# Longer pixel tiles, and a residual added by accumulating DMAs, in a fused Haar wavelet block

### What is the reference?

```python
ll, lh, hl, hh = haar_dwt(x)                      # 80x80, from 2x2 cells
wav = concat([ll, lh, hl, hh], axis=1)            # 1024 channels
fused = relu(bn(conv1x1(wav, fusion_w)))          # 256 channels
sp_in = concat([mean_c(fused), max_c(fused)])     # 2 maps of 80x80
spatial = sigmoid(conv7x7(sp_in, sa_w)) * fused
ch_map = sigmoid(mlp(mean_hw(spatial)) + mlp(max_hw(spatial)))
projected = relu(bn(conv1x1(ch_map * spatial, proj_w)))   # 1024 channels
out = haar_idwt(projected) + x                    # 256 channels, 160x160
```

### Which lines change?

Tiles get 6 or 5 rows, 480 or 400 pixels, 14 to an image; the lag between the halves is 20 slots. The cells are written to `xout`, a ring of four buffers, an accumulating DMA issued by GpSimd adds x from DRAM to them, and SyncE stores them. To make room, `mx`, `sm` and `sigb` lose their second buffer, `junk`, `eye_pad` and `taps` lie in `relu`, the weights are staged in other tiles, and the MLP's weights are kept unpadded. The gates of a slot are made one in its middle and one at its end.

```diff
-ROWS = [5] * 16
+ROWS = [6, 6, 6, 6, 6, 5, 5] * 2
 EXTRA = 6
-        xre = sb("xre", [P, 2, CT, XPM])
+        xout = sb("xout", [P, 4, XPM])
-        cell = sb("cell", [P, XPM])
-        mx = sb("mx", [P, 2, PXM])
-        sm = sb("sm", [P, 2, PXM])
-        sigb = sb("sigb", [P, 2, CPX])
-        junk = sb("junk", [P, CPX], BF16)
+        mx = sb("mx", [P, PXM])
+        sm = sb("sm", [P, PXM])
+        sigb = sb("sigb", [P, CPX])
+        junk = relu[:, :, :].rearrange("p a b -> p (a b)").bitcast(BF16)[:, 0:CPX]
...
-        def residual(eng, ops, kc, i, hand, added):
-            ...
-            eng.wait_ge(xre_landed[kc % 2][i], 16 * (kc // 2 + 1))
-            eng.wait_ge(cell_ready, 2 * (g + 1))
-            x_part = xre[:, kc % 2, i, part_of]
-            ops.tensor_tensor(x_part, x_part, cell[:, part_of], ALU.add).then_inc(added, 1)
...
@@ sync: load_residual is gone
             def store(kc, i):
-                sp.wait_ge(added_v, 2 * kc + i + 1)
-                sp.wait_ge(added_p, 2 * kc + i + 1)
-                sp.dma_start(dram(out_v, kc, i), xre[:, kc % 2, i, 0:4 * px_of(kc)]
-                             ).then_inc(stored[kc % 2][i], 16)
+                g = 2 * kc + i
+                sp.wait_ge(x_added[g % 4], 16 * (g // 4 + 1))
+                sp.dma_start(dram(out_v, kc, i), xout[:, g % 4, 0:4 * px_of(kc)]).then_inc(stored[g % 4], 16)
+            def load_sig(s, c):
+                need(sp, mult_done, CT * (NCH * s.nb + c))
+                sp.dma_start(sigb[:, :], sig_dram[:, c * CPX:(c + 1) * CPX].to_broadcast([P, CPX])
+                             ).then_inc(sigb_landed, 16)
...
+                if s.phase in GATED:
+                    load_sig(s, GATED[s.phase][0])
                 if s.load_second:
                     load_x(s.k + 2, 0)
+                if s.c and not s.c_is_first:
+                    store(s.kc - 1, 0)
+                if s.phase in GATED:
+                    load_sig(s, GATED[s.phase][1])
+                if s.load_second:
+                    load_x(s.k + 2, 1)
                 if s.c and not s.c_is_first:
                     store(s.kc - 1, 1)
@@ gpsimd: residual is gone
+            def add_x(kc, i):
+                g = 2 * kc + i
+                gp.wait_ge(cell_ready, 2 * (g + 1))
+                nc.gpsimd.dma_start(xout[:, g % 4, 0:4 * px_of(kc)], dram(x_v, kc, i), accum_op=ALU.add
+                                    ).then_inc(x_added[g % 4], 16)
+
             def body(s):
+                if s.c:
+                    add_x(s.kc, 0)
                 if s.a:
                     channel_sum(s)
                 if s.c:
+                    add_x(s.kc, 1)
@@ scalar: relus, chunk_means
+                if i == 1 and s.phase and s.phase - 1 in GATED:
+                    act.wait_ge(csum_done, CT * (NCH * s.nb + GATED[s.phase - 1][1] + 1))
+                need(act, sd_ready, 8 * s.kc + 4)
@@ vector: the calls of residual are gone
             def cells(s, i):
                 dve.wait_ge(sd_ready, 4 * (g + 1))
-                need(dve, added_v, g)
-                need(dve, added_p, g)
-                px = cell[:, 0:4 * n_px].rearrange("p (y w c) -> p y w c", w=W2, c=2)
+                need(dve, stored[g % 4], 16 * (g // 4))
+                px = xout[:, g % 4, 0:4 * n_px].rearrange("p (y w c) -> p y w c", w=W2, c=2)
...
+                if s.phase in GATED:
+                    gate(s, GATED[s.phase][0])
                 if s.a:
                     channel_max(s)
...
-                for c in GATED.get(s.phase, ()):
-                    gate(s, c)
+                if s.phase in GATED:
+                    gate(s, GATED[s.phase][1])
```

More of the change, by code:

```diff
@@ L120, in haar_block @@
         ones = sb("ones", [P, 2])
-        eye_pad = sb("eye_pad", [W2, W2 + 2 * PAD])
-        taps = sb("taps", [W2, NK * KS])
-        mlp_w = sb("mlp_w", [P, 4, P])
+        squeeze = sb("squeeze", [P, CT, HID])
+        excite = sb("excite", [HID, C])
         v1 = sb("v1", [P, 5, CT])
@@ L132, in haar_block @@
         pool = sb("pool", [P, CT, 2])
-        hid = sb("hid", [P, 2])
+        hid = sb("hid", [HID, 2])
         logit = sb("logit", [P, CT])
         ch = sb("ch", [P, CT])
-        stage = xre[:, :, :, :].rearrange("p a b c -> p (a b c)")
-        fw = stage[:, 0:CT * 4 * C].rearrange("p (t q c) -> p t q c", t=CT, q=4)
[L139 to L144, removed]
+        eye_pad = relu[0:W2, 0, 0:W2 + 2 * PAD]
+        taps = relu[0:W2, 1, 0:NK * KS]
+        junk = relu[:, :, :].rearrange("p a b -> p (a b)").bitcast(BF16)[:, 0:CPX]
+        stage = fused[:, 1, 2 * THIRD * W2:3 * THIRD * W2]
+        stage2 = fused[:, 0, 2 * THIRD * W2:3 * THIRD * W2]
+        fw = stage[:, 0:CT * 4 * C].rearrange("p (t q c) -> p t q c", t=CT, q=4)
+        fh = xout[:, 0:3, :].rearrange("p a b -> p (a b)")[:, 0:CT * 4 * C].rearrange("p (t q c) -> p t q c", t=CT, q=4)
+        pw = stage2[:, 0:NB * C].rearrange("p (t c) -> p t c", t=NB)
+        tmp = xout[:, 3, 0:4 * C].rearrange("p (q c) -> p q c", q=4)
+        tmp2 = stage2[:, 8 * C:12 * C].rearrange("p (q c) -> p q c", q=4)
+        m1 = mx[0:HID, 0:C]
+        m2 = sm[:, 0:CT * HID].rearrange("p (t h) -> p t h", t=CT)
         pp = [ctx.enter_context(nc.psum_tensor(f"pp{j}", [P, 512], F32)) for j in range(4)]
@@ L154, in haar_block @@
         taps_landed = sem("taps_landed")
-        m_zero = sem("m_zero")
         ident_ready = sem("ident_ready")
@@ L189, in haar_block @@
         sig_stored = sem("sig_stored")
-        sigb_landed = [sem(f"sigb_landed{p}") for p in range(2)]
+        sigb_landed = sem("sigb_landed")
         mult_done = sem("mult_done")
@@ L205, in haar_block @@
         cell_ready = sem("cell_ready")
[L206 to L209, removed]
+        x_added = [sem(f"x_added{p}") for p in range(4)]
+        stored = [sem(f"stored{p}") for p in range(4)]
         LL, LH, HL, HH = range(4)
@@ L228, in halves @@
             return v[:, i, 0:4 * px_of(k)].rearrange("p (s z w) -> p s z w", s=2, w=W2)
-        def residual(eng, ops, kc, i, hand, added):
-            g = 2 * kc + i
-            n = 2 * px_of(kc)
-            part_of = slice(hand * n, (hand + 1) * n)
-            eng.wait_ge(xre_landed[kc % 2][i], 16 * (kc // 2 + 1))
-            eng.wait_ge(cell_ready, 2 * (g + 1))
-            x_part = xre[:, kc % 2, i, part_of]
-            ops.tensor_tensor(x_part, x_part, cell[:, part_of], ALU.add).then_inc(added, 1)
         block = ctx.enter_context(nc.Block())
@@ L253, in _ @@
             sp.dma_start(pw, proj_w.rearrange("(t p) c -> p t c", p=P)).then_inc(w_landed, 16)
-            sp.wait_ge(m_zero, 2)
-            sp.dma_start(m1[0:HID, :], ca_w1).then_inc(mlp_landed, 16)
+            sp.dma_start(m1, ca_w1).then_inc(mlp_landed, 16)
             with nc.allow_non_contiguous_dma(reason="short rows"):
-                sp.dma_start(m2[:, :, 0:HID], ca_w2.rearrange("(t p) h -> p t h", p=P)).then_inc(mlp_landed, 16)
-            sp.dma_start(taps[:, :], sa_w.rearrange("o m y x -> o (m y x)").to_broadcast([W2, NK * KS])
+                sp.dma_start(m2, ca_w2.rearrange("(t p) h -> p t h", p=P)).then_inc(mlp_landed, 16)
+            sp.dma_start(taps, sa_w.rearrange("o m y x -> o (m y x)").to_broadcast([W2, NK * KS])
                          ).then_inc(taps_landed, 16)
@@ L292, in body @@
                     sp.wait_ge(sig_stored, 16 * (s.nb + 1))
-                    load_sig(0)
-                    load_sig(1)
+                if s.phase in GATED:
+                    load_sig(s, GATED[s.phase][0])
                 if s.load_second:
                     load_x(s.k + 2, 0)
[L297 to L304, removed]
+                if s.c and not s.c_is_first:
[4 more added lines that the diff above has]
+                    load_x(s.k + 2, 1)
                 if s.c and not s.c_is_first:
                     store(s.kc - 1, 1)
[L307 to L312, removed]
             for i in range(CT):
@@ L317, in _ @@
                 body(s)
[L318 to L321, removed]
+            for i in range(CT):
+                store(NT - 1, i)
+            for p in range(4):
+                sp.wait_ge(stored[p], 16 * len(range(p, 2 * NT, 4)))
         @block.gpsimd
         def _(gp):
-            nc.gpsimd.memset(m1, 0.0).then_inc(m_zero, 1)
-            nc.gpsimd.memset(mx[:, 1, 0:CT * P], 0.0).then_inc(m_zero, 1)
             nc.gpsimd.memset(ident[:, :], 0.0).then_inc(pool_mem, 1)
-            nc.gpsimd.memset(eye_pad[:, :], 0.0).then_inc(pool_mem, 1)
+            nc.gpsimd.memset(eye_pad, 0.0).then_inc(pool_mem, 1)
             nc.gpsimd.memset(maps[:, :, :], 0.0).then_inc(ones_ready, 1)
@@ L333, in _ @@
                                     base=0, pattern=[[-1, P]], channel_multiplier=1).then_inc(ident_ready, 1)
-            nc.gpsimd.affine_select(out=eye_pad[:, :], in_=eye_pad[:, :], compare_op=ALU.not_equal, fill=1.0,
+            nc.gpsimd.affine_select(out=eye_pad, in_=eye_pad, compare_op=ALU.not_equal, fill=1.0,
```

(55 more changed lines are left out.)

### What did one profiled run look like?

How to read it: one execution, slowest core, us unless ns; L and a number is a source line. 1 busy time by engine, 2 the same in 40 slices (tenths; PEclk the granted TensorE clock), 3 DMA queues, 4 the chain that set the end, 5 groups by cost and what they waited for, 6 DMA issues and landing times. The chain is left out here.

```text
span 2662.8 us, 38109 instructions
## 1 busy us (share of the span) xinstructions
PE 2500.3 (94%) x14532; PEld 2464.6 (93%) x14532; DVE 2317.6 (87%) x3120; ACT 1109.0 (42%) x1572; POOL 680.3 (26%) x396
## 2 busy tenths in 40 slices
PE   4999999999999999999999999999999999976776
PEld 4999999999999999999999999999999999965775
DVE  4756888899889988899888998899888998898998
ACT  2445444454335434354444543354343543333221
POOL 0100122232222322222222322223222232222223
PEclk9999999999999999999999999999999999988998
DMA  4445677777778777787677877777776877665665
GB/s 119 150 159 186 245 265 268 260 275 256 263 258 282 268 255 266 264 272 261 260 261 266 272 259 262 258 282 266 259 270 257 279 263 260 235 224 208 246 242 215
DMA packets 129031, 660.25 MB, mean 248 GB/s; under 512 B 21056, under 2 KB 22096, under 8 KB 128848
## 3 DMA queue, kind: packets, MB, share of 16 engines
q1 hardware_dynamic: 128848, 657.81, 69.9%
HBM read 447.83 MB, written 209.92 MB: 247 GB/s over the span
## 5 line engine op out<-in xcount | busy, mean ns | idle before, releaser
L403 PE MATMUL pp<-y_hi,wp_hi 128*128 128x400 f32 x2048 | 720.2, 352 | 98.6 <-DVE y_lo L701 64.8
L238 POOL TENSOR_TENSOR xre<-xre,cell 128x800 f32<-128x800 f32 x256 | 500.7, 1956 | 1134.4 <-DVE x_lo L639 856.9
L417 PE MATMUL pf<-x_hi,wf_hi 128*128 128x400 f32 x2048 | 723.4, 353 | 8.7 <-ACT fused L560 6.3
L403 PE MATMUL pp<-y_hi,wp_lo 128*128 128x400 f32 x2048 | 720.0, 352 | 0.0
L403 PE MATMUL pp<-y_lo,wp_hi 128*128 128x400 f32 x2048 | 717.9, 351 | 0.0
L417 PE MATMUL pf<-x_lo,wf_hi 128*128 128x400 f32 x2048 | 709.1, 346 | 0.0
L417 PE MATMUL pf<-x_hi,wf_lo 128*128 128x400 f32 x2048 | 708.4, 346 | 0.0
L491 ACT ACTIVATE x_hi<-xin 128x1600 fp32r<-128x1600 f32 x256 | 427.1, 1669 | 582.8 <-PE pf L417 582.8
L639 DVE TENSOR_TENSOR x_lo<-xin,x_hi 128x1600 fp32r<-128x1600 f32 x256 | 475.0, 1856 | 223.3 <-ACT x_hi L491 223.2
L684 DVE SCALAR_TENSOR_TENSOR cell<-sd,both 128x800 f32<-128x800 f32 x512 | 515.9, 1049 | 23.1 <-issue 0.4
L403 PEld LDWEIGHTS pp<-y_hi,wp_hi 128*128 128x128 f32 x2048 | 394.2, 192 | 113.7 <-DVE y_lo L701 72.1
(11 more groups left out here) (84 smaller groups left out, 1318.6 us busy)
## 6 DMA issues: line engine op xcount, KB each, us to landing
xin<-in_x_dram SPq DMA_DIRECT2D x256, 800.0 KB, 4.4
xre<-in_x_dram SPq DMA_DIRECT2D x256, 800.0 KB, 6.2
out_dram<-xre SPq DMA_DIRECT2D x256, 800.0 KB, 5.7
sigb<-sig_scratch SPq DMA_DIRECT2D x64, 400.0 KB, 8.1
xre<-in_L_conv_fusion_w_dram SPq DMA_DIRECT2D x1, 1024.0 KB, 5.1
xre<-in_L_conv_proj_w_dram SPq DMA_DIRECT2D x1, 1024.0 KB, 6.3
sig_scratch<-sig SPq DMA_DIRECT2D x8, 25.0 KB, 5.1
mx<-in_L_conv_ca_w_dram SPq DMA_DIRECT2D x2, 16.0 KB, 5.3
```

The lines of the kernel that those rows point to most:

```text
L238: ops.tensor_tensor(x_part, x_part, cell[:, part_of], ALU.add).then_inc(added, 1)
L403: mm = pe.matmul(pp[j][:, 0:n_px], w[:, kt, cols], y[:, s.pc, kt, 0:n_px], start=(kt == 0 and m == 0), stop=(kt == CT - 1 and m == 2))
L417: mm = pe.matmul(pf[o][:, 0:n_px].rearrange("p (y w) -> p y w", w=W2), w[:, i, q, o * P:(o + 1) * P], v[:, q % 2, :, q // 2, :], start=(i ...
```

### How fast was the old version?

| | before |
|---|---|
| median of 3 runs | 2663.4 us (2661.88 to 2664.03) |
| profiled execution | 2664.62 us, span 2662.8 us |
| granted TensorE clock, mean | 0.98 |
| TensorE busy | 2500.3 us, 94% |
| VectorE busy | 2317.6 us, 87% |
| ScalarE busy | 1109.0 us, 42% |
| GpSimd busy | 680.3 us, 26% |
| DMA traffic | 660.25 MB, mean 248 GB/s |

### What happened to the run time?

The edit saved 2.5% of the run time.

| | before | after |
|---|---|---|
| median | 2663.72 us (2661.88 to 2664.57) | 2597.45 us (2597.0 to 2598.39) |
| span of the profiled execution | 2662.8 us | 2595.1 us |
| last fusion matmul starts | 2325.7 us | 2273.9 us |
| from there to the end | 337.1 us | 321.2 us |
| TensorE busy | 2500.3 us, 94% | 2469.7 us, 95% |

The ratio is 0.9753, with a 95% interval of 0.9736 to 0.9769: 66 us faster. 52 of the 68 us between the two spans are gained before the last fusion matmul starts, 16 behind it.

The account below looks back on a forecast made before the run. The prediction took TensorE to bound the kernel while both halves run and VectorE to set the pace in the last 230 us. Its sum was 2663 - 25 - 48 + 5 = 2595 us, range 2540 to 2715.

Parts of the forecast that it names:

- TensorE sets the pace in the middle: While both halves run, TensorE bounds the kernel: busy 295.54 of 300 us, VectorE 269.33, DMA share 0.75.
- in the middle that hides behind TensorE: While both halves run, taking the residual addition off VectorE, two of 1.03 us a tile, was to save no time.
- Longer tiles save 25 us of matmul overhead: 14 tiles instead of 16 per image save 1,536 of 12,288 large matmuls, 16.5 ns going with each instruction: about 25 us.
- The last slots lose 48 us: At the end, where VectorE sets the pace, twenty tiles at 13.3 us instead of 22 at 14.3 save 48 us.
- 5 us for the last accumulation: At the very end, the last cell waits for an accumulating transfer ahead of its store: 5 us more.
- The waits of VectorE for sigmoid chunks are covered: In four slots of each image, the single sigmoid buffer's added VectorE waits are covered by what the addition frees.
- The way to slower that the prediction named: Accumulation costing double lifts DMA share from 0.75 to 1.0; 5% more per slot gives about 2720 us; slower: chance 0.28.

### Why the time came out as predicted, and the steps did not

The main cause of the 66 us is that VectorE no longer falls behind TensorE in the slots that gate. While both halves of the kernel run, from 133 to 2233 us, TensorE's idle time goes from 26.2 to 2.3 us, and the clock that it lost after such idle times comes back. With cheaper matmuls and more work left for the end, that brings 52 us before the last fusion matmul. In the slots behind it the change brings only 16 us, because the accumulating transfers need 1.76 times the DMA engines' time of plain ones. The prediction of 2595 us met the measured 2597.45 us by luck: the end was forecast too good, the middle was held to be worth nothing beyond its matmuls, and the two errors cancelled.

- **TensorE sets the pace in the middle: right, but taken as complete.** The step that failed is "in the middle that hides behind TensorE", said of the work taken off VectorE. The stretch read for it had TensorE busy for 295.54 of 300 us, and the missing 4.5 us were passed over. Over 133 to 2233 us of the kernel before they add up to 26.2 us of idle time, and the changed kernel has 2.3. About 21 of these 24 us lie behind 433 us, at the end of the four gated slots of an image, where VectorE was busy for 19.82 of 20 us. The clock lost after these waits, added up over stretches of 20 us, is 10.6 us: 1.8 us at four of the six gate phases there, 3.4 at one, none at one. With the 4 rows whose projection moved behind the last fusion (a lag of 114 instead of 110 rows; 48 matmuls of 183 ns for 5 rows, 7 us) and the cheaper matmuls (8 us), the sum is 24 + 11 + 7 + 8 = 50 us, and 52 were measured.
- **What relieved VectorE.** No part of the change did so alone. Leaving GpSimd's half of the addition out of the kernel before, with VectorE's kept, took 25 us off it, and the last fusion came 27 us earlier: GpSimd's adds lengthen VectorE instructions beside them, and `y_lo`, the low part of the projection's input, fell from 836 to 625 ns. VectorE's own half, put back into the changed kernel as an instruction of that size, cost nothing in the middle (last fusion matmul at 2272.9 against 2273.9 us). Short tiles put back alone left TensorE idle for 7.8 us between 133 and 2233 us. The same instruction and short tiles together left it idle for 20.5 us, and cost 15.5 us in the middle against short tiles alone. So with GpSimd's adds gone, long tiles or the freed half each do most of what both do. A chain of steps from 2663.7 us: GpSimd's half off, 2640.5; the rest of the rewriting, with short tiles and VectorE's load kept, 2637.4; the load off, 2614.3; long tiles, 2597.5. The second difference, 3 us, is no more than the kernel before itself moved between groups of runs, but it hides two larger ones: the last fusion matmul comes 13 us later (2299.2 to 2312.1 us) and the end is 14 us shorter (338.5 to 324.5 us). Dearer transfers, other buffers and another order are mixed in them, and which of these costs the 13 us stays open.
- **Longer tiles save 25 us of matmul overhead: wrong in size.** The step took the 16.5 ns that a matmul of 400 columns takes beyond 400 columns' time at 2.4 GHz as a fixed part of each instruction. Most of it grows with the columns: from start to start 400 take 183.0 and 480 take 218.5 ns on average. So 80 more columns cost 35.5 ns, and only some 5.5 ns of an instruction are fixed. All large matmuls need 7,680 x 218.5 + 3,072 x 183.0 ns = 2,240 us against 12,288 x 183.0 ns = 2,249 us, so that the term is 8 us. With short tiles put back the changed kernel took 2614.3 us, so that long tiles are worth 17 us in all, the slack for VectorE included.
- **The last slots lose 48 us: 16 measured, with the longer finish and the cheaper matmuls in it.** VectorE's work for a tile did fall, but it no longer set the pace. Each buffer goes through an accumulation and a store of about 12 us each before it is free, and twelve tiles took 170.1 us, 14.2 us each instead of the 13.3 forecast. The pace before was misread as well: the last 230 us were divided by the tiles, with the 7 us after the last cell in them, which gave 14.3 us a tile; from cell to cell, 14 tiles took 191.2 us, 13.7 each. And the first seven slots of the end, with gates and the MLP, are not of one pace with the rest: they took 132 us before and 127 us after. With a plain transfer in place of the accumulation (no x added) the kernel took 2541.5 us, with all 56 us gained behind the last fusion matmul, and 10.5 us a tile with VectorE nearly always busy. There VectorE does set the pace, and the step would have been too small: the end takes 265 us against 337.
- **5 us for the last accumulation: too small.** From the last cell to the end it is 16 us (2579.1 to 2595.1) against 6.7 us before (2656.1 to 2662.8), 9 us more.
- **The waits of VectorE for sigmoid chunks are covered: right.** VectorE waited 54.1 us for them where it had waited 2.4, and TensorE in the middle for nothing that comes from it. Splitting the gates in the kernel before, with the loads issued as they were, took 2723.1 us: there such waits of VectorE, 61.6 us, were followed by waits of TensorE for VectorE, 34.1 us for `sd` and 14.1 us for `y_lo`.
- **The way to slower that the prediction named, an accumulation that costs double and brings the transfers to a share of 1.0: its mechanism was real, its place was not.** The share rose from 0.75 to 0.96 in the middle without costing TensorE anything: its longest wait there was 0.2 us, and the loads of x, which landed 8.3 us after their issue, kept no engine waiting. With plain transfers on the same queue the share was 0.83, so that 0.13 of the rise belong to the accumulation. It bound only where slots become short, at the end. There the share was already 0.63 at 14.3 us a tile, 9.0 us of transfers. An estimate from it: x is half of them, 4.5 x 1.76 + 4.5 = 12.4 us, and for tiles 8/7 as long 14.2 us, which is the pace measured. A forecast of the last slots with this term in it would have found 20 x 0.9 = 18 us of the error.

The Trainium skill, "Collectives: The Full Stack", in "The bandwidth ceiling: the fold count and why AG ≠ RS ≠ AR", says of ReduceScatter against AllGather that the adding transfer is slower than the copying one not by the addition but because it needs two source reads, with a measured ratio of 1.93. Here the ratio of engine time is 1.76, so that the direction agrees and the size is a little smaller.

The Trainium skill, "SBUF — State Buffer", in "SBUF: two separate sides", says that GpSimd and VectorE share a port pair under an exclusive lock, which a VectorE operation with two SBUF inputs takes against a GpSimd one that reads SBUF, and that the loser blocks for a whole instruction. The trace agrees: a pair of y_lo took 2.79 us beside a GpSimd add of 2.13 us, and a single one 625 ns on average with none. That the ports are the reason, no run here shows by itself.

### What carries over to other kernels?

A stretch in which the engine that sets the pace is 98% busy can still hold most of the gain, if the missing 2% recur at one place: look at it by single slots, and find the slots where another engine is at 99% and the first one waits behind them. Read the waits, not only the busy share: with VectorE's load put back, long tiles had VectorE at 19.92 of 20 us and TensorE did not wait, short ones had it at 18.87 and TensorE did. An accumulating DMA takes an addition off the engines but cost 1.76 times the DMA time of a plain load here, which is free only where the transfers have slack; check the stage with the shortest slots, and count the writing of the cells, the accumulation and the store as one turn of the buffer ring. A pace is read from one tile to the next, not from a stretch divided by its tiles. And a forecast that meets the total should still be compared stage by stage.

### What did the runs show of the hardware?

- A float32r matmul of 128x128 weights takes 183.0 ns for 400 columns and 218.5 for 480, from start to start on average (394 and 1,109 pairs between 1050 and 1400 us of the changed kernel), at the granted clock of 1.0 (2.4 GHz), 1.10 and 1.09 times the columns' time. At the lower level (1.2 GHz) 400 columns took 333 ns, a column for each cycle. So at the full clock something takes a tenth more, and most of it grows with the columns; what it is, these runs do not say.
- An accumulating transfer from DRAM onto SBUF took 5.15 us of the engines' time for each MB (1080 us for 209.73 MB), a plain one on the same queue 2.93 (615 us). Beside the plain one the other queue's 448.07 MB took more, 1379 against 1266 us, so that over all transfers the difference is smaller, about 2350 against 2000 us. The stores and loads beside it landed later too: 11.8 and 8.3 us against 8.1 and 6.1.
- GpSimd's additions of 800 elements made VectorE's y_lo 211 ns longer on average (836 against 625 ns), though the two work on different buffers.
- An idle time of TensorE of 1.8 us in the middle (at 1517 us of the kernel before) was followed by 3.7 us of matmuls at half speed, 333 instead of 183 ns, so that this wait cost about twice its length. Not every wait cost clock: at the gate phase around 2133 us of that kernel TensorE was idle for 4.5 us in 40 us, and the granted clock stayed at 1.00.
